# One convolution multiply on GpSimd instead of VectorE, and two PSUM banks instead of four in the expert down-projection

### Which function is being tuned?

```python
xp = x @ in_w.T + in_b
x_main, x_gate = (xp[..., :E], xp[..., E:])          # E = 2048
xc = conv1d(x_main, conv_w, width 3, depthwise, padding 1)
xc = silu(xc + conv_b)
dt = softplus(xc @ dt_w.T + dt_b)
Bt, Ct, Dt = xc @ B_w.T + B_b, xc @ C_w.T + C_b, xc @ D_w.T + D_b
decay = exp(clip(-dt.mean(-1), -10, 10)); u = Bt * Dt
state = state * d + u_t; ys = (c_t * state).sum(-1)  # scan over the tokens
out = x + (ys * silu(x_gate)) @ out_w.T + out_b
...
# experts: 16 routed (top 4 of 2 groups of 4), inner size 512, and one shared, 2048
combine = router(x2)                                 # sigmoid, top-k, weights * 2.5
routed += combine[:, e] * (relu(x2 @ up[e].T) ** 2 @ down[e].T)   # all 16 experts
shared = relu(x2 @ shared_up.T) ** 2 @ shared_down.T
...
x = x + layernorm(mixer(layernorm(x))); x = x + layernorm(experts(layernorm(x)))
```

### Which lines change?

Two edits. The first of the three operations of each convolution chunk, a multiply by a per-channel weight, is issued on GpSimd instead of VectorE. The matmul groups of the expert down stage alternate between banks 6 and 7 instead of going round banks 6, 7, 2 and 3.

```diff
@@ conv(j)
             for k in range(NCH_E):
                 et = k % 2
                 ea = etmp16[:, TT * et:TT * (et + 1)]
-                op("dve", lambda e, k=k, a=a, ea=ea: e.tensor_scalar(
+                op("pool", lambda e, k=k, a=a, ea=ea: e.tensor_scalar(
                     ea, a[:, XMC * k:XMC * k + 512], c_conv_w[:, 3 * k:3 * k + 1], None, ALU.mult),
                     reads=[ba[k], B_const], writes=[B_et16[et]])
@@ ffn_downs(j, g)
-                    bank = (6, 7, 2, 3)[oc % 4]
+                    bank = 6 + (oc % 2)
                     parts = []
                     for zi in range(16):
```

### What does the profiler show before the change?

How to read it: one execution, slowest core, us unless ns; L and a number is a source line. 1 busy time by engine, 2 the same in 40 slices (tenths; PEclk the granted TensorE clock), 3 DMA queues, 4 the chain that set the end, 5 groups by cost and what they waited for, 6 DMA issues and landing times.

```text
span 5598.4 us, 52411 instructions; the slowest of 8 cores (5577.8 to 5598.4 us)
## 1 busy us (share of the span) xinstructions
PE 4022.2 (72%) x16490; PEld 1627.2 (29%) x16490; DVE 1863.5 (33%) x3602; ACT 1254.4 (22%) x1937; POOL 578.6 (10%) x518
## 2 busy tenths in 40 slices
PE   3565555556689685986689685977689585977596
PEld 1222222222234232432234232432234232432242
DVE  2224201124432434234432524234432524223422
ACT  0022111102223031312223031412223031312141
POOL 1102000011200202011200202010200202010201
PEclk8787777887799887997799787997799787988798
DMA  5453545542233322432234222432233221432142
GB/s 98 111 128 92 133 113 116 121 121 88 69 119 138 105 89 77 143 123 87 69 121 142 99 92 74 143 125 89 73 123 137 95 96 63 143 126 77 61 143 94
DMA packets 193005, 595.81 MB, mean 106 GB/s; under 512 B 23490, under 2 KB 31810, under 8 KB 192722
## 3 DMA queue, kind: packets, MB, share of 16 engines
q1 hardware_dynamic: 155810, 503.87, 25.8%
q0 software_dynamic: 32832, 88.45, 8.8%
q10 hardware_dynamic: 4096, 0.14, 0.0%
HBM read 584.22 MB, written 80.05 MB: 119 GB/s over the span
## 4 chain that ended last, share of the span: by engine, by line
PE 57%; DMA 17%; DVE 11%; issue 11%; POOL 2%; ACT 2%; DVEq 1%; POOLq 0%; ACTq 0%; SPq 0%
PE pb L297 52%; DMA rw<-up_wt 4%; DMA rdn<-dn_wt 4%; DMA outT<-ostage 2%; DVE etmp L512 2%; DMA dn_bf<-rdn 2%; DMA up_bf<-rw 1%; PE pb L630 1%; DMA rw<-in_wt 1%; PE pb L395 1%; PE pb L389 1%; DVE etmp L509 1%; DMA rw<-dt_wt 1%; POOL ostage L989 1%; PE pb L536 1%
## 5 line engine op out<-in xcount | busy, mean ns | idle before, releaser
L297 PE MATMUL pb<-zs,rdn 128*128 128x512 f16 x5120 | 1177.8, 393 | 286.0 <-DVE aob L951 150.8
L297 PE MATMUL pb<-h,rw 128*128 128x512 f16 x5120 | 1219.2, 400 | 128.7 <-DMA rw<-up_wt 128.7
L913 ACT ACTIVATE etmp<-pb 128x512 f16<-128x512 f32 x640 | 382.1, 597 | 1912.7 <-PE pb L297 1895.6
L297 PEld LDWEIGHTS pb<-zs,rdn 128*128 128x128 f16 x5120 | 512.6, 101 | 945.3 <-issue 385.9
L297 PEld LDWEIGHTS pb<-h,rw 128*128 128x128 f16 x5120 | 510.1, 102 | 801.9 <-issue 285.8
L297 PE MATMUL pb<-xm,rw 128*128 128x512 f16 x2048 | 531.4, 405 | 204.9 <-ACT xm L520 176.9
L919 DVE TENSOR_TENSOR zs<-etmp,cw_sb 128x512 f16<-128x512 f16 x512 | 217.6, 425 | 857.7 <-ACT etmp L917 857.7
L955 DVE TENSOR_TENSOR aob<-pb,aob 128x512 f16<-128x512 f32 x256 | 177.0, 691 | 850.8 <-PE pb L297 850.8
L297 PEld LDWEIGHTS pb<-xm,rw 128*128 128x128 f16 x2048 | 197.1, 100 | 511.7 <-issue 321.2
L917 ACT ACTIVATE etmp<-etmp 128x512 f16<-128x512 f16 x512 | 322.1, 629 | 48.0 <-ACT etmp L913 1.1
L297 PE MATMUL pb<-h1a,rw 128*128 128x512 f16 x1024 | 253.0, 410 | 101.4 <-DMA rw<-in_wt 68.2
(11 more groups left out here) (140 smaller groups left out, 2908.3 us busy)
## 6 DMA issues: line engine op xcount, KB each, us to landing
rw<-up_bf SPq DMA_DIRECT2D x280, 512.0 KB, 4.3
rdn<-dn_bf SPq DMA_DIRECT2D x280, 512.0 KB, 4.2
rw<-in_bf SPq DMA_DIRECT2D x112, 512.0 KB, 4.1
rw<-dt_bf SPq DMA_DIRECT2D x112, 512.0 KB, 3.3
rw<-out_bf SPq DMA_DIRECT2D x56, 512.0 KB, 4.3
rw<-up_wt POOLq DMA_DIRECT2D x40, 512.0 KB, 5.3
up_bf<-rw SPq DMA_DIRECT2D x40, 512.0 KB, 2.6
rdn<-dn_wt POOLq DMA_DIRECT2D x40, 512.0 KB, 5.3
```

Of the source, the lines that this page charges most:

```text
L297: e.matmul(oa, lf(), rf(), start=st, stop=sp)),
L913: op("act", lambda e, bank=bank, ea=ea: e.activation(ea, pb[bank][:, :], AF.Relu), reads=[B_pb[bank]], writes=[B_et16[et]])
```

### How long did it take before?

| what | value |
|---|---|
| time, median of 2 runs (lowest to highest) | 5663.97 us (5602.82 to 5725.12) |
| the profiled execution's own time / its span (core 1) | 5599.97 / 5598.4 us |
| busy: TensorE, VectorE, ScalarE, GpSimd | 4022.2, 1863.5, 1254.4, 578.6 us |
| granted TensorE clock, mean of core 1 | 0.849 |
| TensorE waits for the evictions of the shared down stage (line 951), 8 times | 150.8 us |
| TensorE waits for the convolution's activation (line 520), 125 times | 176.9 us |
| the convolution's activation on ScalarE (line 520), one | 725 ns |
| an eviction in the routed down stage (line 955), mean of one | 691 ns |
| GpSimd on 128x512 elements (lines 976 and 683), mean of one | 1366 and 1595 ns |

### Did it help?

New time over old: 1.0278, so slower.

The changed kernel is slower: 1.0278 times the kernel before (95% interval 1.0247 to 1.031). Its profiled execution took 5759.97 us against 5599.97 us.

The account below looks back on a forecast made before the run. It took VectorE to bound TensorE, by the router's chain in the shared down-projection and by its pace in the convolution. Sum: 5600 + 54 - 16 + 32 = 5670 us, range 5625 to 5725.

Parts of the forecast that it names:

- all three places: Shared experts' down-projection, +54 us; convolution, -16 us; tile 0's output-projection and dt weight loads, +32 us.
- the sign of two of them: Forecast signs: shared down-projection slower (+54 us), convolution faster (-16 us), tile 0's weight loads slower (+32 us).
- The two banks: Shared experts' down-projection: TensorE gets two groups ahead, not four, and idles 7 us longer a tile, about +54 us.
- the routed down stages: Other down-projections: an eviction (0.69 us) is shorter than the next group, so two banks suffice.
- The convolution: Convolution chunks: two buffers' turn gives (1.2 + 2.5)/2 = 1.85 us a chunk instead of 1.98, -16 us in all.
- The rival that the prediction named: Convolution: GpSimd's operation takes 2.2 us, 2.35 a chunk, +6 us a tile, 5735 us; slower by over 2%: chance 0.16.
- The late loads of tile 0: Tile 0's output-projection and dt weight loads wait behind GpSimd's convolution work until about 315 us: +32 us, once.
- the hoped-for gain: Convolution: without its first operation VectorE needs about 1.55 us a chunk; the forecast gain was 2 us a tile, 16 in all.

### Why was the prediction wrong?

The main cause, outright: the slowdown of 2.78% is two losses that add up, and the larger is the multiply on GpSimd. With the multiply alone moved the kernel took 1.0177 times the time before (5703 to 5712 us), with the two banks alone 1.011 times (5669 us). The multiply's loss has two halves: with only tile 0's multiply moved the kernel took 45.6 us more, mainly because the weight loads that GpSimd issues wait behind the multiplies; the other half, 52 us by the lengths of the stages in the traces, is the convolution of tiles 1 to 7, which takes 40.2 instead of 32.9 us. The prediction had 5670 us, and 5725 at most; the changed kernel took 5760. It had all three places and the sign of two of them.

- **The two banks: right, a little small.** The prediction said that with two banks TensorE gets two groups ahead of the router's chain instead of four, and has 7 us more to do in each tile, 54 us in all. Tiles 1 to 7 lost 6.9 us on average. Tile 0 lost 17: there GpSimd's loads of the down weights, some 8.7 us apart, can only go on when TensorE frees a buffer. In GpSimd's timeline the sixth of them waited 7.99 us before (the first line), for the write-back of an earlier one, and 21.76 us after, for TensorE:

```profile
615.00 0.53 POOL L932 DMA_DIRECT2D rdn<-dn_wt  x1 [7.99 <-DMA dn_bf<-rdn]
```

```profile
656.49 0.53 POOL L932 DMA_DIRECT2D rdn<-dn_wt  x1 [8.67 <-DMA dn_bf<-rdn]
678.78 0.53 POOL L932 DMA_DIRECT2D rdn<-dn_wt  x1 [21.76 <-PE pb L297]
```

  So the term was 66 us in this stage, of which some 4 to 6 were given back later in tile 0; the kernel with the two banks alone took 64 us more. That the routed down stages would not mind was right: they kept their 247 us a tile.

- **The convolution: the step that failed.** The prediction saw that two buffers make a turn through GpSimd, VectorE and ScalarE, put that turn at 1.2 + 2.5 = 3.7 us, 1.85 a chunk, and so forecast 16 us of gain. The turn was 5.01 us, 2.50 a chunk, and the term was a loss of 52 us in tiles 1 to 7 and 7 more in tile 0. That is 75 of the 90 us by which the change cost more than forecast (160 us against 70). With four buffers instead of two in the changed kernel, the pace fell to 1.95 us a chunk and the time to 5686 us, which shows that the turn was the bound. Two sizes in it were wrong. GpSimd's multiply was guessed at 1.2 us for having one input. No line of GpSimd's 512-column operations in the kernel before had a mean under 1.26 us (line 989; single ones took down to 1.14). The multiply took at least 1.55 us, and up to 1.93 where it started beside a running VectorE operation; from its start to VectorE's it was 2.01. And VectorE's two operations were taken at their old 0.75 us each: the first one of a pair of chunks took 1.10 while GpSimd worked, so they filled 1.96 us, with 0.15 to ScalarE, 0.73 there and 0.16 back to GpSimd. That is 3.00 where 2.5 was used. The Trainium skill's "GPSIMD Engine Reference", section 1, says that GpSimd shares its SBUF interfaces with VectorE, with contention when a VectorE instruction has two SBUF inputs. The trace agrees: the slowed operation reads two tensors from SBUF, and goes from 0.75 to 1.10 and 1.18 us. The Trainium skill's "GPSIMD Engine Reference", section 4.1, calls GpSimd roughly line-rate with one input; here the measurement decides against it, 1.55 us where VectorE took 0.346 for the same multiply.

- **The rival that the prediction named came true by another road.** It said that the kernel would be slower by over 2% if GpSimd's multiply took 2.2 us, at 2.35 us a chunk. The chunk took 2.50 with a multiply of 1.55 to 1.93 us, because VectorE was slowed as well (1.10 instead of 0.75 us).

- **The late loads of tile 0: right, and too small.** The prediction said that the loads behind the convolution would start about 45 us late and that a part would be caught up, leaving 32 us. They started 54.7 us late (324.46 against 269.80), and little of it was caught up: the last dt load went out 45.6 us late, for these loads followed one another at least 8 us apart in both kernels. Counted from the start of VectorE's part of the convolution, the dt stage of tile 0 ended 50 us later, 7 of them the convolution's own; 6 were given back in the tile's experts. So the loads cost some 37 us where 32 were forecast. With tile 0's multiply put back on VectorE in the changed kernel, 42 us came back.

- **Where the hoped-for gain went.** VectorE did lose work, 2.2 us of busy time in the convolution of tile 1. With the turn, the late loads and the lost banks all taken away, the multiply on GpSimd gained 17 us, 0.3%: the pace was 1.95 us a chunk, because the two engines slow each other, against 1.98 with VectorE alone, and most of the gain is GpSimd's head start: it begins a tile's multiplies while VectorE still copies the edge columns, and so the fifth chunk comes 2.0 us sooner.

### What carries over to other kernels?

Before an operation is moved to an idle engine, add up the whole turn of its buffer through every engine, with the durations that those engines show while the others work, and divide by the buffers: idle time on the receiving engine is no measure. Look at what else that engine's program issues behind the moved work, weight loads above all, and at how far each bank lets TensorE run ahead of a long chain: both costs stand in other stages than the edit.

### What did the runs show of the hardware?

GpSimd's multiply of 128x512 fp16 elements by a per-partition scalar took 1.55 us with VectorE idle or in tiny copies, against 0.346 us on VectorE. Beside VectorE operations with two SBUF inputs, the engine that starts second is slowed. In the changed kernel all 63 VectorE operations that started within 0.3 us after a multiply took 0.99 to 1.15 us instead of 0.75, and the multiply kept 1.55 to 1.58 us; the 48 that started 1.2 us or more into a multiply kept 0.75. The 42 multiplies that started during VectorE's second operation took 1.62 to 1.93 us, and that operation kept 0.75. So it is not the one operation that bears it: where the second one started just after a multiply, it was the slow one, here on VectorE's and on GpSimd's timeline in tile 1:

```profile
1413.84 1.13 DVE L516 SCALAR_TENSOR_TENSOR etmp<-xm,c_conv_w,etmp 128x512 f16<-128x512 f16 x1 [0.47 <-DVE etmp L512]
```

```profile
1413.74 1.56 POOL L509 TENSOR_SCALAR etmp<-xm,c_conv_w 128x512 f16<-128x512 f16 x1 [1.56 <-ACT xm L520]
```

With four buffers both are slowed in turn: a median of 1.97 us on GpSimd, and 1.18 us for the VectorE operation that starts some 0.45 us into it. The two engines fall into step at 1.95 us, one GpSimd multiply to two VectorE operations.
